# A Mamba-2 mixer and SwiGLU block: moving the y gate on POOL, the skip term and the carried-state decay

### Which function is being tuned?

```python
zxbcdt = hidden_states @ in_proj_w.T             # gate z, xBC, dt
xBC = silu(conv(xBC) + conv_b)                   # 4 taps, x, B, C
dt = softplus(dt + dt_bias); Adt = -exp(A_log) * dt
D_res = D * x;  xs = x * dt
A_cumsum = cumsum(Adt) in a chunk
L = exp(segment_sum(Adt))
Y_diag = (C B^T * L) @ xs
states = B^T @ (exp(A_cumsum[-1] - A_cumsum) * xs), carried from chunk to chunk
Y_off = (C @ states) * exp(A_cumsum)             # e2 is this exponential
y = (Y_diag + Y_off + D_res) * silu(z)
y = y * rsqrt(mean(y * y over a group)) * norm_w
x = layernorm(x + y @ out_proj_w.T)
x = layernorm(x + lora_swiglu(x))
```

### What was edited?

Four edits. (1) The load of e2 goes; ACT computes e2 by two exponentials of 64 partitions x 768 from Ab, at the end of a step's ACT work, and the next load of Ab waits for them too. (2) POOL's `gated` is split: `summed` (the add) stays ahead of xsd, the multiplication by the gate goes behind the next `x_decayed`. (3) ACT's `skip` goes; `y_direct` on DVE computes D x + pd in one operation, and it moves from the end of the DVE's step to right behind `recur`. (4) `tanh_x` writes a buffer of its own, thx, in the memory of y_lo, so it no longer waits for the turn of xT.

```diff
+        early = ExitStack()
+        thx = sb("thx", [P, TOK], stack=early)
+        early.close()
         y_lo = sb("y_lo", [P, 2, TPG, P], F32R, stack=mix)
...
             def load_ab(n):
                 e.wait_ge(wexp_ok, done(n))
+                e.wait_ge(e2_ok, done(n))
                 e.dma_start(Ab[:, :, :], ...).then_inc(s_ab, 16)
-            def load_e2(n):
-                e.wait_ge(e2_free, done(n))
-                for h in range(HPT):
-                    e.dma_start(e2[h * HD:(h + 1) * HD, :, :], ...).then_inc(s_e2, 16)
...
             def decay_start(n):
-                e.wait_ge(s_e2, 16 * HPT * (n + 1))
-                e.activation(e2[:, :, :], e2[:, :, :], ACT.Exp).then_inc(e2_ok, 1)
-            def skip(n, m):
-                e.wait_ge(x_ok, done(m + 1))
-                e.wait_ge(y_ok, done(n))
-                e.activation(yt[:, :], xT[:, :], ACT.Copy, scale=D_sb[:, ds(n, 1)]).then_inc(y_skip, 1)
+                e.wait_ge(e2_free, done(n))
+                for h in range(HPT):
+                    d = slice(h * HD, (h + 1) * HD)
+                    a = e.activation(e2[d, :, :].rearrange("p (b c) n -> p b (c n)", b=BATCH)[:, :, P:LEN],
+                                     Ab[d, h, :].rearrange("p (b t) -> p b t", b=BATCH)[:, :, P:LEN], ACT.Exp)
+                a.then_inc(e2_ok, 1)
...                                            # ACT, the loop of a group
                     first_tap(m, g + 1)
                     split_x(m + 1)
-                    skip(n - 1, m - 1)
                     wo_split(n - 1, j - 1)
-                    decay_start(n - 1)
-                    tanh_x(m, n, g + 1)
+                    tanh_x(m)
                     split_z(m + 1)
                     tanh_z(m, j, g * CH)
                     decay_args(n)
                     decay_exps(n)
+                    decay_start(n)
...                                            # DVE
-            def silu_x(m):
+            def silu_x(m, n):
                 e.wait_ge(th_x, done(m + 1))
-                e.scalar_tensor_tensor(xT[:, :], xT[:, :], 1.0, u[:, :], ALU.add, ALU.mult).then_inc(x_ok, 1)
+                e.wait_ge(pe_t, done(n))
+                e.wait_ge(y_diag, done(n))
+                e.scalar_tensor_tensor(xT[:, :], thx[:, :], 1.0, u[:, :], ALU.add, ALU.mult).then_inc(x_ok, 1)
             def y_direct(n):
                 e.wait_ge(pe_diag, done(n + 1))
-                e.wait_ge(y_skip, done(n + 1))
-                e.tensor_tensor(yt[:, :], yt[:, :], pd[...], ALU.add).then_inc(y_diag, 1)
+                e.wait_ge(y_ok, done(n))
+                e.scalar_tensor_tensor(yt[:, :], xT[:, :], D_sb[:, ds(n, 1)], pd[...], ALU.mult, ALU.add).then_inc(y_diag, 1)
...                                            # DVE, the loop of a group
                     recur(n)
-                    silu_x(m)
+                    y_direct(n)
                     silu_z(n + 1, j)
+                    silu_x(m, n + 1)
                     y_carried(n)
-                    y_direct(n)
...                                            # POOL, the loop of a group
-                    x_decayed(e, n - 1)
                     low_x(m + 1)
                     exponents(n)
                     low_z(m + 1)
                     low_o(n - 1, j - 1)
+                    summed(n - 1)
+                    x_decayed(e, n)
                     gated(n - 1, j - 1)
```

More of the change, by code:

```diff
@@ L170, in build @@
         s_ab = sem("Ab_loaded")
-        s_e2 = sem("e2_exponent_loaded")
         s_scr = sem("acum_scr_written")
@@ L207, in build @@
         e2_ok = sem("e2_ready")
-        y_skip = sem("y_skip_written")
         yhi_ok = sem("y_hi_ready")
@@ L344, in load_ab @@
                 e.wait_ge(wexp_ok, done(n))
+                e.wait_ge(e2_ok, done(n))
                 e.dma_start(Ab[:, :, :], acum_scr[ds(n * HPT, HPT), :].partition_broadcast(P)).then_inc(s_ab, 16)
-            def load_e2(n):
-                e.wait_ge(e2_free, done(n))
-                for h in range(HPT):
-                    e.dma_start(e2[h * HD:(h + 1) * HD, :, :],
-                                acum_scr[ds(n * HPT + h, 1), :].rearrange("a (c n) -> (a c) n", n=P)
-                                .partition_broadcast(HD)).then_inc(s_e2, 16)
             def load_wo(n):
@@ L366, in group @@
                     load_ab(g * TPG + k)
-                    load_e2(g * TPG + k - 1)
                     load_wo(g * TPG + k)
@@ L371, in group @@
                     load_ab((g + 1) * TPG)
-                load_e2(g * TPG + TPG - 1)
                 if not last:
@@ L384, in _ @@
             e.wait_ge(wexp_ok, done(TILES))
+            e.wait_ge(e2_ok, done(TILES))
             e.dma_start(base_raw[:, :], base_d).then_inc(m_par, 16)
@@ L718, in _ @@
             for s in (h_hi_ok, wdt_hi_ok, wx_hi_ok, wz_hi_ok, wo_scaled, wo_hi_ok, dt_exp, a_exp, tap0, tap0c, th_x, th_c,
-                      th_z, l_relu, l_ok, dec_ok, wst_ok, e2_ok, y_skip, yhi_ok, yhi_early, ysq_ok, m_xhi, m_bhi, m_fhi, m_hi1, m_hi3, m_hi2, m_th, m_ghi):
+                      th_z, l_relu, l_ok, dec_ok, wst_ok, e2_ok, yhi_ok, yhi_early, ysq_ok, m_xhi, m_bhi, m_fhi, m_hi1, m_hi3, m_hi2, m_th, m_ghi):
                 e.sem_inc(s, 1)
@@ L743, in first_tap_c, with tanh_x @@
                              bias=convc[:, ds(g, 1), TAPS], scale=convc[:, ds(g, 1), TAPS - 1]).then_inc(tap0c, 1)
-            def tanh_x(m, n, n_g):
+            def tanh_x(m, q=None):
                 e.wait_ge(taps, done(3 * (m + 1)))
-                e.wait_ge(pe_t, done(n))
-                e.wait_ge(pe_g, done(n_g))
-                e.activation(xT[:, :], u[:, :], ACT.Tanh).then_inc(th_x, 1)
+                e.wait_ge(x_ok, done(m))
+                if q is not None:
+                    e.wait_ge(pe_out, done(q))
+                e.activation(thx[:, :], u[:, :], ACT.Tanh).then_inc(th_x, 1)
             def tanh_c(g):
@@ L820, in split_base @@
                 e.wait_ge(pe_t, done(TILES))
-                e.wait_ge(y_skip, done(TILES))
+                e.wait_ge(y_diag, done(TILES))
                 e.activation(base[:, :], base_raw[:, :], ACT.Copy).then_inc(m_bhi, 1)
@@ L858, in _ @@
             first_tap(0, 0)
-            tanh_x(0, 0, 0)
+            tanh_x(0)
             first_tap_c(0)
@@ L865, in _ @@
             tanh_z(1, 0, 0)
-            tanh_x(1, 0, 1)
+            tanh_x(1)
             decay_args(0)
             decay_exps(0)
+            decay_start(0)
             def group(g, last):
@@ L920, in group @@
                     tanh_z(m + 1, 0, (g + 1) * CH)
-                    tanh_x(m + 1, n, g + 2)
+                    tanh_x(m + 1, (g + 1) * CH - 1)
+                    decay_start(n)
             with e.Fori(0, GROUPS - 1) as g:
@@ L1060, in y_direct @@
                 e.wait_ge(pe_diag, done(n + 1))
-                e.wait_ge(y_skip, done(n + 1))
-                e.tensor_tensor(yt[:, :], yt[:, :], pd[:, :, :].rearrange("p c n -> p (c n)"), ALU.add).then_inc(y_diag, 1)
+                e.wait_ge(y_ok, done(n))
+                e.scalar_tensor_tensor(yt[:, :], xT[:, :], D_sb[:, ds(n, 1)], pd[:, :, :].rearrange("p c n -> p (c n)"),
+                                       ALU.mult, ALU.add).then_inc(y_diag, 1)
             def y_carried(n):
@@ L1158, in _ @@
             e.tensor_copy(a_tok[:, :, :], pw[:, :, :]).then_inc(dt_cp, 1)
-            silu_x(0)
+            silu_x(0, 0)
             taps_c(0)
@@ L1219, in group @@
                                 ALU.mult).then_inc(g_ok, 1)
-                silu_x(m0 + 1)
+                silu_x(m0 + 1, n0)
                 with e.Fori(1, TPG) as j:
@@ L1394, in exponents, with summed @@
                                 ALU.subtract).then_inc(wexp_ok, 1)
-            def gated(n, k):
+            def summed(n):
                 e.wait_ge(y_diag, done(n + 1))
@@ L1404, in gated @@
                 e.sem_inc(e2_free, 1)
+            def gated(n, k):
+                e.wait_ge(y_add, done(n + 1))
                 e.wait_ge(z_ok, done(n + 1))
@@ L1437, in group, with tile @@
                 low_z(m0 + 2)
-                with e.Fori(1, TPG) as j:
+                x_decayed(e, n0)
+                def tile(j, decayed=True):
                     m, n = m0 + 1 + j, n0 + j
-                    x_decayed(e, n - 1)
                     low_x(m + 1)
@@ L1444, in group @@
                     low_o(n - 1, j - 1)
+                    summed(n - 1)
+                    if decayed:
+                        x_decayed(e, n)
                     gated(n - 1, j - 1)
+                if last:
+                    with e.Fori(1, TPG - 1) as j:
+                        tile(j)
+                    tile(TPG - 1, False)
+                else:
+                    with e.Fori(1, TPG) as j:
+                        tile(j)
                 m, n = m0 + TPG + 1, n0 + TPG
                 if not last:
-                    x_decayed(e, n - 1)
                     low_x(m + 1)
```

### Where does the old version spend its time?

One profiled execution on the slowest core, in us unless ns is written; L12 is line 12 of the kernel. 1 busy time (PEld: TensorE's weight loads), 2 busy tenths in 40 slices (PEclk: granted clock), 3 DMA queues, 4 the chain that ended last, 5 costly groups with the idle time before them and its releaser, 6 DMA issues.

```text
span 1940.0 us, 33260 instructions
## 1 busy us (share of the span) xinstructions
PE 1792.6 (92%) x10359; PEld 1486.4 (77%) x10359; DVE 1506.6 (78%) x1505; ACT 1150.4 (59%) x2125; POOL 786.9 (41%) x696
## 2 busy tenths in 40 slices
PE   5998999899998999899989999999989998699998
PEld 4777787778877787778777877778777877578877
DVE  7888868887887868886898688886888688884444
ACT  2687737773777547773878377654777377632221
POOL 1365215541555135531664155513553165333310
PEclk8999999999999999999999999999999999899999
DMA  4334214330434033411433043403342143302210
GB/s 143 120 122 122 66 44 132 111 114 5 133 100 143 19 91 107 137 65 43 130 113 114 5 134 112 132 16 92 115 128 65 44 136 108 96 11 72 77 32 38
DMA packets 68294, 173.98 MB, mean 90 GB/s; under 512 B 9168, under 2 KB 20720, under 8 KB 60080
## 3 DMA queue, kind: packets, MB, share of 16 engines
q1 hardware_dynamic: 68272, 173.69, 29.7%
HBM read 171.04 MB, written 2.62 MB: 90 GB/s over the span
## 4 chain that ended last, share of the span: by engine, by line
PE 38%; issue 22%; DVE 15%; ACT 10%; DMA 7%; POOL 6%; DVEq 1%; SPq 1%; ACTq 1%; POOLq 0%
DMA e<-acum_scr 7%; ACT L L769 4%; PE pd L538 4%; PE pd L540 4%; PE pd L539 4%; DVE u L989 3%; PE px L439 3%; PE px L441 3%; PE px L440 3%; POOL yt L1402 3%; PE pz L439 3%; PE pz L440 3%; PE pz L441 3%; PE pw L504 2%; DVE ysum L1097 2%
## 5 line engine op out<-in xcount | busy, mean ns | idle before, releaser
L1023 DVE TENSOR_TENSOR L<-L,G 128x1024 f32<-128x1024 f32 x128 | 272.3, 2166 | 117.9 <-ACT L L781 117.9
L769 ACT ACTIVATE L<-Ab,a_col 128x128 f32<-128x128 f32 x1024 | 306.4, 390 | 13.1 <-POOL a_col L1389 8.8
L989 DVE SCALAR_TENSOR_TENSOR u<-px,convx,u 128x1022 f32<-128x1022 f32 (+2 forms) x216 | 275.3, 1274 | 19.1 <-DVE u L989 9.9
L439 PE MATMUL pz<-hT_hi,wz_hi 128*128 128x512 f32 (+1 forms) x664 | 274.2, 413 | 0.9 <-DVE u L989 0.9
L439 PE MATMUL px<-hT_hi,wx_hi 128*128 128x512 f32 (+1 forms) x664 | 267.8, 403 | 0.9 <-DVE u L989 0.8
L441 PE MATMUL pz<-hT_hi,wz_lo 128*128 128x512 f32 (+1 forms) x664 | 261.4, 394 | 0.0
L441 PE MATMUL px<-hT_hi,wx_lo 128*128 128x512 f32 (+1 forms) x664 | 261.3, 393 | 0.0
L440 PE MATMUL pz<-hT_lo,wz_hi 128*128 128x512 f32 (+1 forms) x664 | 260.2, 392 | 0.0
L440 PE MATMUL px<-hT_lo,wx_hi 128*128 128x512 f32 (+1 forms) x664 | 259.9, 391 | 0.0
L1379 POOL TENSOR_TENSOR wz_lo<-wz_raw,wz_hi 128x512 fp32r<-128x512 f32 x73 | 116.2, 1592 | 258.4 <-ACT wz_hi L730 258.4
L538 PE MATMUL pd<-wo_hi,y_hi 128*128 128x512 f32 x512 | 204.5, 399 | 2.1 <-DVE y_lo L1085 2.1
(11 more groups left out here) (167 smaller groups left out, 3798.6 us busy)
## 6 DMA issues: line engine op xcount, KB each, us to landing
Ab<-acum_scr SPq DMA_DIRECT2D x64, 1024.0 KB, 8.5
e<-acum_scr SPq DMA_DIRECT2D x128, 256.0 KB, 7.3
wx_raw<-in_wpair SPq DMA_DIRECT2D x73, 256.0 KB, 3.0
wz_raw<-in_wpair SPq DMA_DIRECT2D x73, 256.0 KB, 3.1
wo_raw<-in_wo SPq DMA_DIRECT2D x64, 256.0 KB, 2.6
wx_raw<-in_w1T SPq DMA_DIRECT2D x10, 256.0 KB, 2.9
wz_raw<-in_w3T SPq DMA_DIRECT2D x10, 256.0 KB, 2.9
wo_raw<-in_w2T SPq DMA_DIRECT2D x10, 256.0 KB, 2.9
```

What stands on the lines that cost most here:

```text
L439: e.matmul(ps[0:rows, b, :], w_hi[:, k, 0:rows], hT_hi[:, k, t], start=(k == 0), stop=False)
L769: a = e.activation(L[:, h, c, :], Ab[:, h, c * P:(c + 1) * P], ACT.Relu, bias=a_col[:, c, h:h + 1], scale=-1.0)
L989: e.scalar_tensor_tensor(u3[:, :, back:LEN], ps[:, :, 0:LEN - back], w(TAPS - 1 - back), u3[:, :, back:LEN], ALU.mult, ALU.add).then_inc(s ...
L1023: e.tensor_tensor(L[:, h, :, :], L[:, h, :, :], G[:, :, :], ALU.mult).then_inc(gl_ok, 1)
```

### What were the times without the change?

| what | value |
|---|---|
| median of 3 runs (lowest to highest) | 1940.11 us (1937.33 to 1944.26) |
| the profiled execution: time and span | 1940.0 us |
| busy PE / DVE / ACT / POOL | 1792.6 / 1506.6 / 1150.4 / 786.9 us |
| L769, one argument of L, 16 to a tile: mean, x1024 | 390 ns |
| L781, one exponential of 128x1024, 2 to a tile, from 506.84 | 1.99 us the pair |
| L1023, the pair of products L G at 489.96 and at 507.92 | 2.35 and 4.64 us |
| L1406, POOL's product y yt at 508.42 | 3.05 us |
| mean granted TensorE clock | 0.985 |

### What did the forecast say?

The prediction took a new ring through Ab's load, about 17.8 us, to bound each group step at 17.6 to 17.8 us; 1.4 us off some 50 steps, about 70 us, gave 1870 us, 8 in 10 between 1838 and 1908.

### Faster or slower?

Run time went down by 6.1%.

The kernel takes 1824.76 us (1823.92 to 1825.54), against 1942.18 us for the kernel before in the same comparison: a ratio of 0.9394, 95% interval 0.9368 to 0.9420. That is 117 us less; the forecast was 70 us less.

A forecast was written before the change was run, and what follows sets the result against it.

The forecast's parts named there:

- PE has about 17 us of work in a step and stands waiting for xsd, 87.9 us in all: Group loops: a step takes 19.2 us, PE has about 17 us of work and waits before states for xsd, 87.9 us total.
- The ring that sets the step runs through e2's load, and the change cuts it: Group loops: y_carried, y_direct, POOL's add, e2's load and exponential set the step; roughly 10 us from issue to exponential leave.
- The gate behind xsd takes its 3 us off the products: POOL's 3 us product no longer runs beside DVE's times_g, whose pair took 4.64 us beside it and 2.35 alone.
- ACT's work hardly changes: ACT loses the skip and the 128x1024 exponential and gains two of 768 elements, about 1.6 us.
- A new ring through Ab of 17.8 us sets the step at 17.6 to 17.8 us: Ab held until e2 is made: arguments 4.8, exponentials 2.2, e2 1.6, issue 0.5, landing 8.5, start 0.2 us.
- Ab might land faster: Ab's ring would be less than about 17.8 us if Ab lands faster without e2's 512 KB beside it; no size given.
- The next ring, of taps and tanh: Group loops: the ring of taps, tanh_x, tanh_z, L, times_g and xs comes to about 17 us.
- 1.4 us off each of some 50 steps; group tails stay: Some 50 steps at the old pace lose 1.4 us each, about 70 us; group tails and the feed-forward stay.
- The gain is about what PE waits for xsd: The gain of about 70 us is nearly what PE waits for xsd, 87.9 us in all.
- Ab, issued later and alongside the weight loads, might land late and make it slower: Ab, issued about 1.7 us later, lands after 11 us, not 8.5; ring 20.3 us, total about 2000 us; slower 0.05.

### Why was the prediction right in direction and too small in size?

The main cause of the gain is the place of POOL's gate, its multiplication of y. Ahead of xsd it ran beside DVE's two products L G (the decay matrix times C B^T), and these stand in the ring that sets the step (L's arguments and exponentials, the products, xs, the taps of the convolution, tanh_x, tanh_z, and again L's arguments). With the gate alone put back there, the changed kernel took 1902.4 us instead of 1824.8: the pair of products went from 2.67 to 4.57 us and the step from 16.68 to 18.15 us. The same gate at the same place, cut into two instructions of 512 tokens, gave 1841.2 us and a pair of 3.46 us. Two POOL instructions whose results nothing on the chain needs, added at the old place with the gate left behind xsd, lengthened the pair too, to 3.2 us (copies, 1836.3 us) and 3.45 us (products of two tiles, 1844.4 us). So the two engines take turns by whole instructions: with the gate in one piece one product took 1.22 us and the other 3.42 us, which is its own 1.2 us and most of the gate's 2.4; with the gate in halves the other took 2.32. Behind xsd the gate runs beside DVE's taps, which read one operand from PSUM, and neither slows: two taps take 2.69 us as before and the gate 2.39 us in place of 3.05.

This agrees with the Trainium skill, page "SBUF — State Buffer", sections "Who interferes with whom" and "SBUF: two separate sides": a DVE instruction with both inputs in SBUF and a GpSimd instruction that reads SBUF contend for one pair of ports, which the first keeps for the whole instruction, while a DVE instruction with at most one SBUF input, outside its two-port modes, does not contend. The 3.42 us of the second product and the taps' unchanged 2.69 us are this case's numbers for both halves of it.

Point by point:

- *PE has about 17 us of work in a step and stands waiting for xsd, 87.9 us in all.* Right: PE's work is 16.68 us, and the wait fell to 0.8 us.
- *The ring that sets the step runs through e2's load, and the change cuts it.* Half right. The ring is real: in the kernel before the steps of the group shown were uneven, 17.7 to 20.3 us, and ACT stood 5.31 us before e2's exponential. But just under it lay the ring with the slow products. With e2 taken from Ab and nothing else changed the kernel took 1926.4 us, 16 us less than before, at an even 18.7 us a step. With the load alone put back into the changed kernel it took 1854.2 us, 29 us more. The load was worth 16 to 29 us of the 117, and 6 us where the gate still slowed the products.
- *The gate behind xsd takes its 3 us off the products.* Right, and worth far more than the clause it was given: 78 us when undone. The pair came to 2.67 us and not to the 2.35 it takes alone, for POOL's add of the carried part still runs 0.45 us into the first product, which took 1.53 us instead of 1.22.
- *ACT's work hardly changes.* Right: 1150.4 us before, 1127.3 after; the two exponentials of 64 partitions take 1.68 us against the 1.6 forecast. Their worth is the load they replace.
- *A new ring through Ab of 17.8 us sets the step at 17.6 to 17.8 us.* This is the step that failed. The sum took 8.5 us for Ab's landing, as measured in the kernel before; that Ab might land faster was said, but not priced. It landed in 4.7 us, so the same sum is 17.8 - 3.8 = 14.0 us, under PE's 16.68. The next ring, of taps and tanh, was put at about 17 us; by the runs it is 13.6 + 2.67 = 16.3 us, under PE too. So steps fell to PE's own 16.68 us. With 4.7 us in it, the forecast's own sum would have left its 17 us as the limit: 2.2 us off each of 50 steps, about 110 us.
- *1.4 us off each of some 50 steps; group tails stay.* The 19.2 us from which this starts were those of the slowest of eight groups; over all eight a step took 18.87 us, so it lost 2.2 us. From one group to the next the time fell from 210.3 to 195.2 us: 13.2 of these 15.1 us lie in the six steps that were timed, 1.9 in the seventh and the tail, which the forecast left as they were.
- *The gain is about what PE waits for xsd.* It is more: PE's busy time also fell by 28.2 us for the same 10359 matmuls. Part of this is the granted clock. In seven steps of the kernel before it fell to its lower level behind waits for xsd of 2.1 to 3.2 us, and in five of these states came out at 2.92 or 2.93 us instead of 1.60; one of them, and the busy times and clock (the third figure from the end) of the 2 us that follow that wait, read

```profile
553.21 2.93 PE L504 MATMUL pw<-xsd,B_tok 128*128 128x128 f32 x12 [2.52 <-POOL xsd L293]
```

```profile
553.00:555.00 2.00, 1.79 (x8) 1.79 (x9) 1.87 (x2) 0.00 (x0) 1.75 (x4) 0.51 0.20 80
```

The clock is 0.51 there, the lower of its two levels (1.2 GHz), and 1.00 again from 557 on. With e2 from Ab alone PE waited just as long in all (86.9 us), never over 1.7 us at once, no step's states took that long but the last tile's, which waits for DVE's xsd in every run, and PE's busy time was 10.5 us less. The other 17.7 of the 28.2 us were not taken apart. They may be short waits that pass for busy time: with the gate ahead in halves PE's busy time was 18.6 us more than in the changed kernel at the same mean clock (0.99), while its weight loads waited 24.4 us for xsd and its matmuls 0.8.
- *The skip inside y_direct* was given no term of its own. With it, y_direct's earlier place and thx alone, the kernel took 1908.5 us, 34 us less than before: y_direct and silu_z leave the load's ring, and the step is 18.16 us, set by the ring with the slow products.
- *Ab, issued later and alongside the weight loads, might land late and make it slower.* It was issued later, but 5.4 us behind the last weight load instead of 0.7 to 1.2, when these had landed, and no load of e2 followed: it landed in 4.7 us. With e2's load back in the changed kernel, and Ab 1.2 to 2.0 us behind the weights, it landed in 6.3 us (the median). Every kernel without e2's load also issued Ab later behind the weights, so how much each of the two gave stays open.

The parts do not add up: alone, e2 from Ab gives 16 us and the order of y_direct 34; with both, 40; the gate's place then gives 78. Each ring hid what lay under it until the last of them went.

### What carries over to other kernels?

When a wait is traced back to a ring, work out the next ring under it too, with the durations as they are beside what runs then; removing the first alone gives only the difference. An engine with idle time still costs if its instruction falls beside a two-operand SBUF operation of DVE on the chain: move it beside DVE work that reads PSUM (78 us here), or cut it into shorter instructions (61 us). A landing time read beside other loads is not the landing time once these are gone or further away. And a step taken from one stretch is checked against the others: the one used here was the slowest of eight.

### What did the runs show of the hardware that was not expected?

Cutting a POOL operation in two made POOL slower (4.16 us instead of 3.09) and the kernel 61 us faster, since only one half came between DVE's two products. The load of Ab, 1 MB, landed in 8.5 us with three weight loads of 256 KB issued in the 2.3 us ahead of it and 512 KB of e2 behind it on the same queue, and in 4.7 us with the weights 5.4 us and more ahead and no e2. And the total of PE's waits understated their price: two kernels that waited 87.9 and 86.9 us for xsd differed by 16 us in time, 10.5 of it in PE's busy time, and only in the first, with waits up to 3.2 us, did the clock fall to its lower level in the steps.
